# Slot attention: another order of GpSimd's scaling, VectorE's query and the outgoing turn

### What is the reference?

```python
Pn = rmsnorm(P, input_norm_w)
k_proj = Pn @ Wk.T
v_proj = Pn @ Wv.T
for _ in range(NUM_ITERS):                      # 3
    sn = rmsnorm(slots, slot_norm_w)
    q_proj = sn @ Wq.T
    scores = jnp.einsum('bkd,bmd->bkm', q_proj, k_proj) * SCALE
    attn = jax.nn.softmax(scores, axis=-2)      # over the slots
    attn = attn / (jnp.sum(attn, axis=-1, keepdims=True) + EPS)
    updates = jnp.einsum('bkm,bmd->bkd', attn, v_proj)
    slots = gru_cell(updates, slots, ...)
...
x = x + slots                                   # then five more blocks
```

### Which lines change?

GpSimd's list: the scaling of half 0 comes ahead of the next step's query. VectorE's list: its part of that query comes between the two centrings, and the output's addition after both. The outgoing turn is written to the gates' bank, and stands behind the turn of the update in TensorE's list; the wait for the output's addition moves from the sums to the gates.

```diff
@@ GpSimd
                 for s in range(STEPS):
+                    scale(s, 0)
                     if s + 1 < STEPS:
                         query(s + 1)
-                    for b in range(NB):
-                        scale(s, b)
+                    scale(s, 1)
                     for b in range(NB):
                         weigh(s, b)
@@ VectorE
-                    nc.vector.tensor_tensor(c.X[:, p, :], U[t % 2][:, 256:384], c.X[:, p, :], ALU.add).then_inc(added, 1)
+                    nc.vector.tensor_tensor(c.X[:, p, :], G[:, 0:128], c.X[:, p, :], ALU.add).then_inc(added, 1)
...
                     if s < STEPS:
                         centre(s, 0, link)
+                    if ahead:
+                        query(s + 1)
+                    if s < STEPS:
+                        centre(s, 1, link)
                     if v >= 0 and round_of(v) == R - 1:
                         finish(v)
-                    if s < STEPS:
-                        centre(s, 1, link)
-                    if ahead:
-                        query(s + 1)
@@ TensorE, sums
                     if s >= 2:
                         pe.wait_ge(slots, s - 1)
-                        if round_of(s - 2) == R - 1:
-                            pe.wait_ge(added, pair_of(s - 2) + 1)
@@ TensorE, gate
                     if t > 0:
                         pe.wait_ge(n_in, t)
+                        if round_of(t - 1) == R - 1:
+                            pe.wait_ge(added, pair_of(t - 1) + 1)
@@ TensorE, turn_out
-                    nc.tensor.transpose(U[t % 2][:, 256:384], slots_of(t)[:, :], c.ident[:, :]).then_inc(out_turned, 1)
+                    nc.tensor.transpose(G[:, 0:128], slots_of(t)[:, :], c.ident[:, :]).then_inc(out_turned, 1)
@@ TensorE, the list
-                    if v >= 0 and round_of(v) == R - 1:
-                        turn_out(v)
                     if ahead:
                         query(s + 1)
                     if 0 <= t < STEPS:
                         turn_update(t)
+                    if v >= 0 and round_of(v) == R - 1:
+                        turn_out(v)
                     if 1 <= s <= STEPS:
                         sums(s - 1)
```

### What does the profiler show before the change?

One profiled execution on the slowest core, in us unless ns is written; L12 is line 12 of the kernel. 1 busy time (PEld: TensorE's weight loads), 2 busy tenths in 40 slices (PEclk: granted clock), 3 DMA queues, 4 the chain that ended last, 5 costly groups with the idle time before them and its releaser, 6 DMA issues. The chain is left out here.

```text
span 2473.1 us, 52606 instructions
## 1 busy us (share of the span) xinstructions
PE 2028.9 (82%) x21576; PEld 1562.5 (63%) x21576; DVE 1436.6 (58%) x4023; ACT 1002.3 (41%) x1914; POOL 920.4 (37%) x668
## 2 busy tenths in 40 slices
PE   3888787887885325279999999999999999576998
PEld 2888787787884224146666666666666666374665
DVE  4666667667665330446666666666666665543444
ACT  1333323333232101136666666666666666211221
POOL 2656646656552032433333333333333331030000
PEclk9899999998798557569999999999999999767999
DMA  6105006015000211455555555555555551001000
GB/s 186 55 28 176 12 28 187 1 48 166 1 1 1 86 34 34 96 134 134 135 135 126 127 128 126 128 126 128 127 129 135 135 121 42 17 2 58 1 1 18
DMA packets 118800, 207.32 MB, mean 84 GB/s; under 512 B 12672, under 2 KB 77216, under 8 KB 118560
## 3 DMA queue, kind: packets, MB, share of 16 engines
q1 hardware_dynamic: 117536, 201.86, 31.7%
q0 software_dynamic: 1024, 2.10, 0.4%
HBM read 117.82 MB, written 4.26 MB: 49 GB/s over the span
## 5 line engine op out<-in xcount | busy, mean ns | idle before, releaser
L1166 DVE CUSTOM_DVE_ANT_0 ma_masked_scores<-ma_scores,ma_mask_bias 128x512 bf16<-128x512 f32 (+1 forms) x1024 | 558.2, 572 | 345.5 <-PE ma_scores L1087 342.4
L1234 ACT ACTIVATE ma_eT<-ma_scoresT 128x512 f32<-128x512 f32 (+1 forms) x832 | 480.9, 596 | 169.4 <-PE ma_scoresT L1106 147.3
L1106 PEld LDWEIGHTS ma_scoresT<-ma_q_blocks,ma_k_stack 99*128 99x128 bf16 (+1 forms) x3328 | 259.3, 99 | 177.6 <-issue 21.3
L1087 PE MATMUL ma_scores<-ma_k_stack,ma_q_blocks 96*128 96x512 bf16 (+1 forms) x1024 | 338.9, 342 | 11.2 <-DMA ma_k_stack<-ma_k_parts 3.8
L1106 PE MATMUL ma_scoresT<-ma_q_blocks,ma_k_stack 99*128 99x128 bf16 (+1 forms) x3328 | 322.7, 219 | 0.0
L513 PE MATMUL sa_scores<-sa_qT,sa_ctxT 128*128 128x64 f32 x2496 | 310.0, 289 | 10.1 <-DMA sa_ctxT<-in_ctxT 9.4
L1104 PE MATMUL ma_scoresT<-ma_eyes,ma_mask_bias 128*128 128x512 bf16 (+1 forms) x832 | 316.5, 380 | 0.0
L513 PEld LDWEIGHTS sa_scores<-sa_qT,sa_ctxT 128*128 128x128 f32 x2496 | 309.0, 207 | 10.9 <-issue 9.7
L1033 POOL CAST ma_k_parts<-ma_k_rest 128x1601 bf16<-128x1601 f32 x32 | 48.6, 1518 | 554.5 <-DVE ma_k_rest L1156 554.5
L1117 PE MATMUL ma_sums<-ma_eT,ma_v 128*17 128x128 f32 x6656 | 219.4, 274 | 0.0
L1042 POOL TENSOR_SCALAR ma_mask_bias<-ma_mask_raw 128x1601 bf16<-128x1601 int32 x32 | 180.3, 5634 | 65.6 <-PE ma_scoresT L1106 63.1
(11 more groups left out here) (284 smaller groups left out, 3018.6 us busy)
## 6 DMA issues: line engine op xcount, KB each, us to landing
ma_k_stack<-ma_k_parts SPq DMA_DIRECT2D x384, 200.1 KB
sa_ctxT<-in_ctxT SPq DMA_DIRECT2D x32, 800.5 KB, 7.0
ma_ctxT<-in_ctxT SPq DMA_DIRECT2D x32, 800.5 KB
ma_mask_raw<-in_mask SPq DMA_DIRECT2D x64, 400.2 KB, 6.5
sa_pn<-in_ctx SPq DMA_DIRECT2D x32, 768.0 KB
ma_q_stack<-ma_k_stack SPq DMA_DIRECT2D x12, 256.0 KB, 6.1
tm_w<-in_ew SPq DMA_DIRECT2D x24, 128.0 KB, 2.5
cm_wi<-in_wi SPq DMA_DIRECT2D x1, 2048.0 KB, 8.9
```

Source lines behind the costliest of these rows:

```text
L1087: nc.tensor.matmul(S1[r % 2][:, 0:w], Q[k][0:ROWS, 4 * a + j, :], KS[k][0:ROWS, 4 * a + j, o:o + w], start=True, stop=True).then_inc(score ...
L1106: last = nc.tensor.matmul(out[0:h, 128 * j:128 * j + 128], KS[kb][0:ROWS + 3, 4 * av + j, 128 * ch:128 * ch + h], Q[kb][0:ROWS + 3, 4 * av ...
L1166: nc.vector.tensor_tensor_reduce(out=masked[r % 2][:, 0:w], in0=S1[r % 2][:, 0:w], in1=mb[k][:, o:o + w], scale=1.0, scalar=-3e38, op0=ALU ...
L1234: nc.scalar.activation(ET[g % NE][0:h, :], S2[g % 3][0:h, :], ACT.Exp).then_inc(exped, 1)
```

### What were the times without the change?

| what | value |
|---|---|
| time, median of 3 runs | 2470.35 us (2467.74 to 2474.76) |
| the profiled execution: time, span | 2474.8 us, 2473.1 us |
| mean granted TensorE clock, whole span | 0.896 |
| stretch 200 to 350 us: PE, DVE, POOL, ACT busy | 121.81, 102.38, 93.15, 52.26 us of 150 |
| scores of twelve successive steps begin at | 212.14, 227.49, 244.85, 262.22, 280.04, 295.08, 308.12, 321.15, 335.11, 348.85, 363.15, 376.53 us, the next at 389.56 us |
| of these, followed by a step with preparation | the five from 212.14 to 280.04 |

### What was predicted before the run?

Plain steps were taken as bound by a four-engine loop, preparation steps by VectorE's list. A turn loses 7 x 1.7 + 5 x 2.2 = 22.9, less 3: 20 us; four turns 80 us; 2470 - 80 = 2390 us, range 2366 to 2420.

### What happened to the run time?

The edit saved 5.0% of the run time.

The changed kernel takes 2348.28 us (median of 4 runs, 2347.0 to 2349.42) against 2470.61 us before: a ratio of 0.9503, 95% interval 0.9487 to 0.952. The profiled execution has a span of 2345.2 us, 127.9 us less than the profiled one before. Every ratio compares executions in the fast state; one execution of a later kernel, 2503.79 us, fell in the slow one and stays out of its ratio.

The account below looks back on a forecast made before the run.

Parts of the forecast that it names:

- The path: Plain steps: a 13.03 us loop through four engines; taking centring 1 (about 2.1 us) out leaves TensorE itself as the loop.
- The plain step: Plain step: 13.03 - 1.96 = 11.1 us, say 11.3 with engines handing over; 1.7 us saved in each.
- The clock: Plain steps: each taken at 13.03 us, saving 7 x 1.7 us a turn, with no term for lower-clock steps.
- The steps with preparation: Steps of 15.0 to 17.8 us, bound by VectorE's list: 5 x 2.2 us saved a turn, less 3 given back.
- a fourth turn alike: Last turn, without preparation: taken to save 20 us like the others, making 80 us over four turns.
- The outgoing turn: Last-round steps: the sums drop their 1.40 us wait for the output's addition; slow sums give back perhaps 0.7 us.
- VectorE's part of the query between the two centrings: Plain steps: takes centring 1, about 2.1 us, out of the loop that runs through four engines.
- The other side: TensorE without pauses gets a lower clock: 11.1 us of work takes over 13.5 us, kernel about 2490 us; slower 0.03.

### Why was the prediction wrong?

It named the right path and the right direction and forecast 2390 us, 80 us less; 122 us came off, outside its range of 2366 to 2420 us.

- **The path, right; the cure named for it, only half.** Forecast: TensorE waits in every plain step for a query that stands behind VectorE's second centring, GpSimd's root and its scaling, and that wait goes because the second centring leaves the loop. Shown: a plain step fell from 13.03 to 10.99 us, and TensorE's waits for the query fell from 77.1 to 6.1 us over the 47 steps from the first scores to the last. This is the main cause. With GpSimd's new list alone the kernel took 2371.1 us, 100 of the 122 us, and a plain step the same 10.99 us, though the second centring still stood ahead of the query; with VectorE's new list alone, which takes that centring out, a plain step took 11.54 us. The wait can be ended without touching that centring, by scaling the first half ahead of the root.
- **The plain step, a little too dear.** 13.03 - 1.96 = 11.07 us of work was rounded up to 11.3 us "where engines hand over". No such loss appeared: the matmuls ran back to back. 28 steps gave 56.8 us where 28 x 1.7 = 47.6 us were counted.
- **The clock, the step that failed.** This is the largest term of the miss. The sum took 1.7 us off each of the seven plain steps of a turn, as though all had lasted 13.03 us, and put what the lower clock cost at nothing. The twelve starts that it had before it showed four of seven at 13.4 to 14.3 us, and the first plain step of the last turn lasted 18.79 us at a granted clock of 0.56. Over 28 plain steps that was 24.9 us above the shortest step; after the change it was 0.1 us. Only the opposite was weighed, that work without pauses would be granted a lower clock. Shown: with unused matmuls in the pause and nothing else changed, the kernel before took 2446.5 us, 25 us less, with 24 us gone from the plain steps of its trace and the clock at 0.97 to 1.00 in them; with a pause of about 2.7 us put into the changed kernel's plain steps it took 2475.7 us, with steps of 19.58 us at clock 0.57 to 0.60. The Trainium skill, in "TensorE: Matmul & The Clock Gate", section "A second HAM failure mode: psum-queue depth-cycling", tells of a kernel that idles briefly between its groups of matmuls, often enough that the clock goes back and forth between its half and its full rate. The trace agrees, with 1.96 us of pause in each 13.03 us step and 18 of 28 steps stretched.
- **The steps with preparation, right in kind, short in size.** 2.2 us were to be saved in each, less 3 us a turn given back by sums at half speed: 24 us for the 15. Measured were 32.4 us. The sum counted a fourth turn alike, another 8 us; in its place the first four steps and the end gave 13.8 us. The two traces are 127.9 us apart, 48 more than the sum: the clock is 24.8 of these, the size of the plain step 9, the steps with preparation 8 and the two ends 6.
- **The outgoing turn, not priced.** The sum named the 1.40 us wait ahead of the last-round sums and gave its removal no term of its own. In the old order moving the turn and its wait won nothing: 2475.4 us, ratio 1.0024 (1.0004 to 1.0043). TensorE then waited up to 4.3 us for the query between 200 and 650 us (3.2 before), and four steps ran at clock 0.60 to 0.61. Behind the new lists it counts: with both new lists but the old turn, its wait and the old place of the output's addition, the kernel took 2372.2 us, 24 us more than the changed one. There TensorE waits 23.0 us in all ahead of the turn and 10.3 us for the addition. The sums start late and run at about half speed (5.57 against 3.10 us in the first last-round step of a turn), the query's turn stands behind the sums, and ScalarE's list has half 1's exponential behind the query's copy, so VectorE, which adds it up, waits too (3.3 us in that step, against 0.8). How the 24 us divide between the turn's place, its wait and the place of the addition is open. By "PSUM — Partial Sum Buffer", section "PSUM bank collisions raise a hardware error", of the Trainium skill, two engines must not touch one bank in the same partitions at the same time, even at different columns. The old turn shares a bank with the sums, and the sums wait for the addition that reads it. Every kernel here keeps such a wait, so no run shows a collision.
- **VectorE's part of the query between the two centrings, worth less than thought.** Alone it gave 2384.5 us. Beside GpSimd's new list, with the old turn, it added nothing that could be measured: 2372.2 against 2371.1 us. Either list alone ends most of the wait, and the second one finds nothing left in plain steps. What VectorE's part is worth once the turn has moved too was not tried.
- **The other side.** The prediction's way to a slower kernel was a lower clock for a TensorE without pauses. It did not come: no plain step of the changed kernel was below 1.00.

### What carries over to other kernels?

A pause of TensorE costs more than its length where it comes back in every step: price the stretch at the lower clock too, by comparing equal steps with each other (here 13.03, 13.96, 14.30 and 18.79 us for the same work) before multiplying the shortest. The parts of a reordering don't add up. GpSimd's and VectorE's new lists were worth 100 and 87 us alone and 100 us together. The outgoing turn's new bank, place and wait won nothing alone; behind the two lists, and with the output's addition moved too, they were worth 24 us. Ask of a wait whether it is slack in the order that will be, not in the one that is. An in-order list ties strangers: sums that run late on TensorE held back an exponential on ScalarE because the query's copy stood ahead of it.

### What did the runs show of the hardware?

- More work made the kernel faster: eight unused matmuls per plain step, 2.05 us of TensorE's time in a pause, took 25 us off (2471.3 to 2446.5 us).
- Between kernels that do the same work, a pause of TensorE of 0.48 us in each 11.54 us step left the clock at 1.00 in all 28 plain steps; 1.96 us in 13.03 us stretched 18 of 28; 2.74 us in steps of 13.84 us gave six whole steps at 0.57 to 0.60.
- One longer pause can be followed at once by the lower clock: with the outgoing turn alone moved, TensorE waited 4.25 us for the query in one step, and the scores behind it took 11.19 us in place of 5.92.
- Unsteady clocks show as spread: the changed kernel's runs lie within 2.4 us of each other, those with the pause put back within 30 us, leaving out the longest (2503.8 us).
